# Keys and probabilities in block order, eight heads to a move, and new engine orders in a four-stage attention kernel

## The chip, the cores and the metric

The kernel runs on one core of a Trainium2 chip. The metric is the time of one execution in device microseconds (us); each figure for the kernel before or after is the median of several executions. One execution is also recorded by the hardware profiler, and every row below is from that record.

## The reference

The input `x` has 16 batches of 128 tokens with 128 channels, and each batch has a context of 120 rows of 64. Four modules follow each other: `L0`, `L1` and `L3` are one attention each over the context, and `L2` is a decoder of six layers with 16 heads of 64. Nearly all the time goes into `L2`:

```
for each of 6 layers, for each of 16 batches:
    tn = layernorm(t);  t = t + softmax(mask(q(tn) k(tn)^T / 8)) v(tn) @ sa_ow + sa_ob      # 16 heads, 128 x 128
    tn = layernorm(t);  t = t + softmax(mask(q(tn) k(ctx)^T / 8)) v(ctx) @ ca_ow + ca_ob    # 16 heads, 128 x 120
    tn = layernorm(t);  t = t + relu(tn @ w1 + b1) @ w2 + b2
```

Everything is float32. The order of the keys within a softmax row does not matter to the result as long as scores, mask and values agree on it.

## The kernel before

**Phases.** `front` computes `L0` and `L1` and multiplies the cross-attention weights of all layers together ahead of time; `decoder` computes `L2`; `l3` computes `L3`. The decoder's 96 items (layer by layer, batch by batch) run through a software pipeline: one loop body, a *step*, works on several items at once. Every engine has its own list of calls in the step, written out by hand, and walks it strictly in order; the argument of a call says which item it is on, so `sa_scores(2, 0)` is group 2 of item n and `ca_project(-3)` belongs to item n-3. Semaphores carry the dependences between engines (`need`, `held`). Most steps run as a hardware loop; at the changes of layer the list of SP (the engine that issues transfers) is unrolled, since it loads the next layer's weights there.

**One attention.** The 16 heads go in four groups of four (`NG`, `GH`). For a group, TensorE (PE) makes the scores (`sa_scores`, `ca_scores`, line 1147), VectorE (DVE) adds the mask and takes the minimum (`masks`, line 1587), ScalarE (ACT) takes exponentials and sums (`exps`, line 1355), DVE takes reciprocals (`sa_over`, `ca_over`), and GpSimd (POOL) multiplies (`sa_norm` line 1468, `ca_norm` line 1473). The probabilities must then stand with keys on the partitions. DVE turns 32x32 blocks (`turn_blocks`, line 1616), and a *move* of four DMAs on SP's queue puts the four partition quarters of `blocks` into the four block columns of `pT` (`sa_move` line 997, `ca_move` line 1003). PE multiplies `pT` with the values (`sa_outputs` line 1171, `ca_outputs` line 1181), and the output projection sums over heads (`sa_project`, `ca_project`, line 1187).

The turning reads every fourth key, so that block row and move together give the keys back in their order:

```
nc.vector.transpose(blocks[g % 2][:, :, :, :],
                    probs[g % 2][:, :, :].rearrange("q h (c j) -> q j h c", j=BLK))
...
for i in range(BLK):
    sp.dma_start(pT[g % 2][:, i, :, :], blocks[g % 2][32 * i:32 * i + 32, :, :, :]).then_inc(pT_in[g], 16)
```

`ca_move` does the same with 30 source rows and 120 destination partitions. Two buffers of `blocks` and `pT` alternate between groups, so a move waits until the outputs of two groups earlier have been multiplied.

**Around it.** A layer norm is `stats` (DVE), `rstd` (POOL, lines 1442 and 1444), `centre` (DVE, line 1571), `turn` (PE, line 1097), `affine` (ACT, line 1335) and then the projections (line 1112). `sa_add`, `ca_add` and `ff_add` (DVE) write the residual rows. PSUM banks are shared in a fixed order of users (`s_users`, `pv_users`, `pj_users` and so on): a user waits until the one before it has been copied out.

Of the kernel before, what the change touches and what calls it, by code (L numbers as in the profile page):

```python
# [25 lines left out]
I32 = mybir.dt.int32  # L26
# [10 lines left out]
NG = 4  # L37
GH = H // NG
BLK = S // 32
MOVED = 16 * BLK  # L40
# [466 lines left out]
def front(nc, a, sb, sem, banks, t_all, ctxT, ctx_all, ident, started, ahead):  # L507


    with ExitStack() as ctx:  # L510
# [25 lines left out]
        with nc.Block() as block:  # L536
            @block.sync
            def _(sp):
# [11 lines left out]
                sp.dma_start(ahead.sa_mask[:, :, :].bitcast(I32), a["mask_BxSxS_ik0"].rearrange("b q k -> q b k")).then_inc(mask_in, 16)  # L550
                sp.dma_start(ahead.ca_mask[:, :, :].bitcast(I32), a["mask_Bx1xS2_if1"].rearrange("b o k -> o b k").to_broadcast([S, B, SC])).then_inc(mask_in, 16)
# [151 lines left out]
def decoder(nc, a, sb_, sem_, banks, t_all, ctxT, ctx_all, ident, started, ahead, l3_weights):  # L703
    with ExitStack() as ctx:
# [23 lines left out]
        probs = [buf(f"probs{i}", [S, GH, S]) for i in range(2)]  # L728
        c_masked = [buf(f"c_masked{i}", [S, GH, SC]) for i in range(2)]
        c_probs = [buf(f"c_probs{i}", [S, GH, S]) for i in range(2)]  # L730


        blocks = [buf(f"blocks{i}", [S, BLK, GH, 32]) for i in range(2)]
        c_blocks = [buf(f"c_blocks{i}", [S, BLK, GH, 32]) for i in range(2)]


        pT = [buf(f"pT{i}", [S, BLK, GH, 32]) for i in range(2)]
        c_pT = [buf(f"c_pT{i}", [S, BLK, GH, 32]) for i in range(2)]

# [23 lines left out]
        sa, ca, ff = Norm("sa"), Norm("ca"), Norm("ff")  # L763
# [16 lines left out]
        class Weight:  # L780


            def __init__(self, name, used):
# [16 lines left out]
        s_users = ((0, masked_done[0], 0),  # L800
                    (1, masked_done[1], 0),
                    (2, masked_done[2], 0),
                    (3, masked_done[3], 0))

        cs_users = ((0, cmasked_done[0], -2),
                    (1, cmasked_done[1], -2),
                    (2, cmasked_done[2], -2),
                    (3, cmasked_done[3], -2))

        pv_users = (("sa_outputs1", oT_ready[1], -1),  # L810
                    ("sa_outputs2", oT_ready[2], -1),
                    ("sa_outputs3", oT_ready[3], -1),
                    ("sa_turn", sa.tnT_ready, 1),
                    ("sa_outputs0", oT_ready[0], 0))

        cpv_users = (("ca_outputs1", coT_ready[1], -3),
                    ("ca_outputs2", coT_ready[2], -3),
                    ("ca_outputs3", coT_ready[3], -3),
                    ("ff_turn", ff.tnT_ready, -3),
                    ("ca_outputs0", coT_ready[0], -2),  # L820
                    ("ca_turn", ca.tnT_ready, -1))

        pj_users = ((("query0", q_ready[0], 0),
                    ("ca_query0", cq_ready[0], -2),
                    ("value0", v_ready[0], 0),
                    ("sa_project", sa_out, -1),
                    ("up", hid_ready, -3),
                    ("key0", k_ready[0], 1)),
                    (("ca_query1", cq_ready[1], -2),
                    ("key1", k_ready[1], 0),  # L830
                    ("query1", q_ready[1], 0),
                    ("ca_project", ca_out, -3),
                    ("value1", v_ready[1], 0),
                    ("down", ff_out, -3)))
# [60 lines left out]
        with nc.Block() as block:  # L895
            @block.sync
            def _(sp):
# [74 lines left out]
                def body(n, at):  # L972
# [26 lines left out]
                    def ca_move(g, k):  # L999
                        need(cblocks_ready[g], k)  # L1000
                        need(cpv_done[(g - 2) % NG], k if g >= 2 else k - 1)
                        for i in range(BLK):
# [3 lines left out]
                    next_layer(load_q, w_q[0], 0, 0)  # L1006
                    next_layer(load_down, w_down, -4)
                    if live(n, -3):
                        ca_move(2, -3)
                    arrived(w_up, -4)  # L1010
                    arrived(w_b1, -4)
                    next_layer(load_cq, w_cq[1], -2, 1)
                    if live(n, -3):
                        ca_move(3, -3)
                    arrived(w_k[0], 0)
                    arrived(w_q[0], 0)
                    arrived(w_down, -4)
                    next_layer(load_cq, w_cq[0], -2, 0)
                    next_layer(load_cob, w_cob, -3)
                    if live(n, -1):  # L1020
                        sa_move(2, -1)
                    arrived(w_cq[1], -2)
                    next_layer(load_k, w_k[1], 0, 1)
                    next_layer(load_sob, w_sob, -1)
                    if live(n, -1):
                        sa_move(3, -1)
                    arrived(w_cq[0], -2)
                    arrived(w_cob, -3)
                    next_layer(load_v, w_v[0], 0, 0)
                    next_layer(load_q, w_q[1], 0, 1)  # L1030
                    if live(n, 0):
                        sa_move(0, 0)
                    arrived(w_k[1], 0)
# [735 lines left out]
```

## Time and profile before

| | |
|---|---|
| Time of 3 executions | 2930.28 to 2938.72 us, median 2932.72 us |
| The profiled execution | 2927.74 us, of which span on the core 2925.8 us |
| TensorE clock granted, mean | 0.944 of full speed |
| Busy share: PE, DVE, ACT, POOL | 86%, 76%, 63%, 42% |
| DMA engines busy, mean | about 32% |

The span runs from the first to the last instruction. The page's count of busy time leaves out instructions that issue DMAs, so SP has no share in the table; its queue is seen only in the timeline. A busy share is an average over the whole span, and says little about which wait ends last in a step.

### The profile page before, as it was taken

How to read it: one execution, taken by the hardware profiler on the slowest of the kernel's cores; microseconds unless marked ns; L12 is line 12 of the kernel's file. 1: busy time of each engine (PE TensorE's matmuls, PEld its weight loads, DVE VectorE, ACT ScalarE, POOL GpSimd, SP SyncE). 2: the span in 40 equal slices, each digit the busy share in tenths (PEclk: the TensorE clock that was granted, in tenths of full speed). 3: DMA queues.
4: the chain of work that ended last, by engine and by line, in shares of the span. 5: the costliest groups of instructions: out<-in, count | busy, mean ns of one | idle time of the engine just before them, and what ended most of it. 6: DMA issues, size and time to landing. Idle time of an engine off the chain costs nothing. (4 is left out here: it accounts for less than half of the span.)

```text
span 2925.8 us, 80454 instructions
## 1 busy us (share of the span) xinstructions
PE 2522.2 (86%) x21328; PEld 1990.3 (68%) x21328; DVE 2224.6 (76%) x9882; ACT 1853.2 (63%) x7641; POOL 1225.8 (42%) x2058
## 2 busy tenths in 40 slices
PE   7689889888888989888888888889888888888877
PEld 6567667676676767667676766767676676666655
DVE  3578888778877778788777887777787777878764
ACT  2376676666766666676666766666676666666642
POOL 1344444344444434444444444444344444444431
PEclk9899999899999989999989999999999989999986
DMA  6523333333223333222333232333222333332320
GB/s 151 121 71 74 75 75 74 104 83 77 73 70 78 96 90 75 73 72 73 94 89 82 73 76 72 89 87 86 72 72 73 78 97 86 76 75 69 76 62 26
DMA packets 486940, 235.08 MB, mean 80 GB/s; under 512 B 68093, under 2 KB 478821, under 8 KB 486885
## 3 DMA queue, kind: packets, MB, share of 16 engines
q1 hardware_dynamic: 486804, 233.98, 32.2%
q10 hardware_dynamic: 80, 0.49, 0.1%
q8 instruction: 19, 0.31, 0.0%
q14 instruction: 37, 0.30, 0.0%
HBM read 31.89 MB, written 1.05 MB: 11 GB/s over the span
## 5 line engine op out<-in xcount | busy, mean ns | idle before, releaser
L1468 POOL TENSOR_TENSOR L_probs<-L_probs,L_part 128x512 f32<-128x512 f32 x384 | 399.3, 1040 | 592.5 <-DVE L_part L1607 592.5
L1355 ACT ACTIVATE L_probs<-L_masked,L_least 128x128 f32<-128x128 f32 x1536 | 594.9, 390 | 49.7 <-DVE L_blocks L1616 45.9
L1355 ACT ACTIVATE L_c_probs<-L_c_masked,L_c_least 128x120 f32<-128x120 f32 x1536 | 582.2, 383 | 4.1 <-DVE L_c_blocks L1616 4.1
L1616 DVE STREAM_TRANSPOSE L_blocks<-L_probs 128x512 f32<-128x512 f32 x384 | 425.5, 1108 | 163.9 <-DMA L_pT<-L_blocks 159.4
L1473 POOL TENSOR_TENSOR L_c_probs<-L_c_probs,L_c_part 128x480 f32<-128x480 f32 x384 | 378.8, 986 | 232.8 <-DVE L_c_part L1611 226.8
L1587 DVE CUSTOM_DVE_ANT_0 L_c_masked<-bank,L_ca_mask_now 128x120 f32<-128x120 f32 x1536 | 342.2, 279 | 146.8 <-PE bank L1147 70.2
L1171 PE MATMUL bank<-L_pT,L_v 128*64 128x128 f32 x3072 | 266.7, 298 | 202.6 <-DMA L_pT<-L_blocks 202.4
L1616 DVE STREAM_TRANSPOSE L_c_blocks<-L_c_probs 128x512 f32<-128x512 f32 x384 | 426.1, 1110 | 1.0 <-DMA L_c_pT<-L_c_blocks 0.8
L1587 DVE CUSTOM_DVE_ANT_0 L_masked<-bank,L_sa_mask_now 128x128 f32<-128x128 f32 x1536 | 348.9, 282 | 36.6 <-PE bank L1147 36.4
L1171 PEld LDWEIGHTS bank<-L_pT,L_v 128*64 128x64 f32 x3072 | 181.7, 145 | 284.9 <-DMA L_pT<-L_blocks 246.2
L1181 PE MATMUL bank<-L_c_pT,L_ctx_vals 120*64 120x256 f32 x1536 | 253.3, 408 | 130.9 <-DMA L_c_pT<-L_c_blocks 130.8
L1330 ACT ACTIVATE L_oT<-bank 128x256 f32<-128x256 f32 x192 | 72.6, 378 | 404.2 <-PE bank L1171 404.2
L1442 POOL TENSOR_SCALAR L_ff_ve<-L_ff_mv 128x1 f32<-128x1 f32 x96 | 21.2, 221 | 703.0 <-DVE L_ff_mv L1554 703.0
L1147 PEld LDWEIGHTS bank<-L_keys_now,L_cqT 64*128 64x128 f32 x3072 | 219.8, 202 | 114.1 <-issue 111.1
L1355 ACT ACTIVATION_READ_ACCUMULATOR L_c_probs<-L_c_masked,L_c_least 128x1 f32 x1536 | 291.7, 190 | 0.0
L1355 ACT ACTIVATION_READ_ACCUMULATOR L_probs<-L_masked,L_least 128x1 f32 x1536 | 289.5, 188 | 0.0
L1147 PE MATMUL bank<-L_keys_now,L_cqT 64*128 64x120 f32 x3072 | 285.0, 308 | 1.9 <-ACT L_cqT L1330 1.7
L1147 PE MATMUL bank<-L_kT,L_qT 64*128 64x128 f32 x3072 | 267.8, 293 | 2.1 <-ACT L_qT L1330 2.1
L1187 PE MATMUL bank<-L_co,L_c_oT 128*128 128x128 f32 x1536 | 256.5, 335 | 0.8 <-issue 0.8
L1187 PEld LDWEIGHTS bank<-L_co,L_c_oT 128*128 128x128 f32 x1536 | 236.0, 243 | 16.3 <-issue 10.0
L1147 PEld LDWEIGHTS bank<-L_kT,L_qT 64*128 64x128 f32 x3072 | 203.4, 188 | 63.4 <-issue 37.9
L1112 PE MATMUL bank<-L_sa_tnT,L_wq 128*128 128x128 f32 x1536 | 225.3, 291 | 14.6 <-issue 4.8
(161 smaller groups left out, 4747.5 us busy)
## 6 DMA issues: line engine op xcount, KB each, us to landing
L_pT<-L_blocks SPq DMA_DIRECT2D x1536, 64.0 KB, 2.2
L_c_pT<-L_c_blocks SPq DMA_DIRECT2D x1536, 60.0 KB, 2.3
comb_q<-in_caqT SPq DMA_DIRECT2D x6, 512.0 KB, 3.9
comb_o<-in_L_xattn_ca_ow SPq DMA_DIRECT2D x6, 512.0 KB, 5.7
L_cq<-L_cq_all SPq DMA_DIRECT2D x12, 256.0 KB, 2.4
L_sa_wo<-in_L_xattn_sa_ow SPq DMA_DIRECT2D x6, 512.0 KB, 3.6
L_co<-L_co_all SPq DMA_DIRECT2D x6, 512.0 KB, 3.0
L_w<-in_L_xattn_ff_w SPq DMA_DIRECT2D x12, 256.0 KB, 2.9
```

The lines of the kernel that those rows point to most:

```text
L1112: last = nc.tensor.matmul(out[:, j * S:(j + 1) * S], weights[:, c * 128:(c + 1) * 128], rhs, start=True, stop=True)
L1147: last = nc.tensor.matmul(bank[e][:, j * w:(j + 1) * w], queries[rows, p, :], keys(rows, p), start=True, stop=True)
L1171: last = nc.tensor.matmul(pv_b[e * D:(e + 1) * D, (j // 2) * S:(j // 2 + 1) * S], v[:, h * D:(h + 1) * D], pT[g % 2][:, :, j, :], start=Tr ...
L1181: last = nc.tensor.matmul(cpv_b[e * D:(e + 1) * D, 0:2 * S], ctx_vals[:, :], pairs[:, e], start=True, stop=True)
L1187: last = nc.tensor.matmul(bank[:, 0:E], oT[:, p, :], wo[:, p, :], start=(p == 0), stop=(p == NP - 1))
L1330: need, lambda out, in_, scale=1.0: nc.scalar.activation(out, in_, ACT.Copy, scale=scale))
L1355: last = nc.scalar.activation(probs[g % 2][:, j, 0:w], masked[g % 2][:, j, :], ACT.Exp, bias=least[:, h:h + 1], scale=-1.0, accum_out=tota ...
L1442: nc.gpsimd.tensor_scalar(st.ve[:, :], st.mv[:, 1:2], LN_EPS, None, ALU.add).then_inc(st.ve_done, 1)
L1468: nc.gpsimd.tensor_tensor(probs[g % 2][:, :, :], probs[g % 2][:, :, :], bcast(part[:, g * GH:(g + 1) * GH], [S, GH, S]), ALU.mult).then_in ...
L1473: nc.gpsimd.tensor_tensor(c_probs[g % 2][:, :, 0:SC], c_probs[g % 2][:, :, 0:SC], bcast(c_part[:, g * GH:(g + 1) * GH], [S, GH, SC]), ALU. ...
L1587: last = nc.vector.tensor_tensor_reduce(out=masked[g % 2][:, j, :], in0=bank[j % 2][:, (j // 2) * w:(j // 2 + 1) * w], in1=mask[:, :], sca ...
L1616: nc.vector.transpose(blocks[g % 2][:, :, :, :], probs[g % 2][:, :, :].rearrange("q h (c j) -> q j h c", j=BLK)).then_inc(ready[g], 1)
```

## The change

Five edits come together. (1) Masks and context are laid out on the host, and the keys of self-attention by a second transpose with a permuted identity, so that scores come out with keys in block order: all keys j, j+4, j+8, ... of one block beside each other. (2) The turning then reads runs of 32 (or 30, in rows of 32) contiguous values. (3) `blocks` and `pT` hold two groups, and one move carries eight heads: 4 DMAs with 1 KB runs, two moves for each attention, 16 DMAs an item where there were 32. Both moves use 32 source rows and 128 partitions. (4) `sa_turn` makes two transposes, and its `affine` copies 256 columns where it copied 128. (5) All five engines get new lists of calls, and the orders of the PSUM users follow them.

```diff
-        blocks = [buf(f"blocks{i}", [S, BLK, GH, 32]) for i in range(2)]
+        blocks = [buf(f"blocks{i}", [S, BLK, GM * GH, 32]) for i in range(MOVES)]
...
-                    def sa_move(g, k):
-
-                        need(blocks_ready[g], k)
-                        need(pv_done[(g - 2) % NG], k if g >= 2 else k - 1)
-                        for i in range(BLK):
-                            sp.dma_start(pT[g % 2][:, i, :, :], blocks[g % 2][32 * i:32 * i + 32, :, :, :]).then_inc(pT_in[g], 16)
+                    def sa_move(i, k):
+
+                        need(blocks_ready[GM * i + GM - 1], k)
+                        need(pv_done[GM * i + GM - 1], k - 1)
+                        for b in range(BLK):
+                            sp.dma_start(pT[i][:, b, :, :], blocks[i][32 * b:32 * b + 32, :, :, :]).then_inc(pT_in[i], 16)
...
-                            sp.dma_start(c_pT[g % 2][0:SC, i, :, :], c_blocks[g % 2][32 * i:32 * i + SC // 4, :, :, :]).then_inc(cpT_in[g], 16)
+                            sp.dma_start(c_pT[i][:, b, :, :], c_blocks[i][32 * b:32 * b + 32, :, :, :]).then_inc(cpT_in[i], 16)
...
-                        nc.tensor.transpose(bank[:, 0:S], st.z[:, :], ident[:, :]).then_inc(st.turned, 1)
+                        last = nc.tensor.transpose(bank[:, 0:S], st.z[:, :], ident[:, :])
+                        if st is sa:
+                            last = nc.tensor.transpose(bank[:, S:2 * S], st.z[:, :], ident_blocks[:, :, :].rearrange("p j c -> p (j c)"))
+                        last.then_inc(st.turned, 1)
...
-                        project_T(wk, sa.tnT[:, :], pj[i], i, k_done[i])
+                        project_T(wk, tn_blocks, pj[i], i, k_done[i])
...
+                    def norm(g, probs, part, w, ready):
+                        these = probs[g % 2][:, :, :, 0:w]
+                        over = part[:, g * GH:(g + 1) * GH].unsqueeze(2).unsqueeze(3).to_broadcast([S, GH, BLK, w])
+                        nc.gpsimd.tensor_tensor(these, these, over, ALU.mult).then_inc(ready[g], 1)
...
-                        nc.vector.transpose(blocks[g % 2][:, :, :, :],
-                                            probs[g % 2][:, :, :].rearrange("q h (c j) -> q j h c", j=BLK)).then_inc(ready[g], 1)
+                        nc.vector.transpose(blocks[g // GM][:, :, g % GM * GH:(g % GM + 1) * GH, :],
+                                            probs[g % 2][:, :, :, :].rearrange("q h j c -> q j h c")).then_inc(ready[g], 1)
```

The first place is SP's queue in the hardware loop: every row is a run of DMAs with their destination, source and partitions x 1 x elements. Before, one step issues eight runs of four:

```order
L1003 DMA L2_c_pT0<-L2_c_blocks0 120x1x128 x4
L1003 DMA L2_c_pT1<-L2_c_blocks1 120x1x128 x4
L997 DMA L2_pT0<-L2_blocks0 128x1x128 x4
L997 DMA L2_pT1<-L2_blocks1 128x1x128 x4
L997 DMA L2_pT0<-L2_blocks0 128x1x128 x4
L1003 DMA L2_c_pT0<-L2_c_blocks0 120x1x128 x4
L1003 DMA L2_c_pT1<-L2_c_blocks1 120x1x128 x4
L997 DMA L2_pT1<-L2_blocks1 128x1x128 x4
L1065 REGISTER_ALU
L1065 COMPARE_AND_BRANCH
```

The same place of the changed kernel, from one step's first run to its branch:

```order
L1004 DMA L2_pT1<-L2_blocks1 128x1x256 x4
L1010 DMA L2_c_pT1<-L2_c_blocks1 128x1x256 x4
L1004 DMA L2_pT0<-L2_blocks0 128x1x256 x4
L1010 DMA L2_c_pT0<-L2_c_blocks0 128x1x256 x4
L1064 REGISTER_ALU
L1064 COMPARE_AND_BRANCH
```

There are half as many DMAs, each with runs twice as long, and self- and cross-attention alternate.

The second place is PE's list from `ca_project` (the row that reads `L_co`) to `ff_turn` (the row that reads `L_ff_z`) and what follows. Before:

```order
L1187 MATMUL bank<-L_co,L_c_oT 128x128 x8
L1171 MATMUL bank<-L_pT,L_v 64x128 x4
L1147 MATMUL bank<-L_keys_now,L_cqT 128x120 x4
L1147 MATMUL bank<-L_kT,L_qT 128x128 x4
L1187 MATMUL bank<-L_sa_wo,L_oT 128x128 x8
L1097 MATMUL bank<-ident,L_ff_z 128x128
```

The changed kernel, in the same stretch:

```order
L1098 MATMUL bank<-L_ident_blocks,L_sa_z 128x128
L1189 MATMUL bank<-L_sa_wo,L_oT 128x128 x8
L1189 MATMUL bank<-L_co,L_c_oT 128x128 x8
L1114 MATMUL bank<-L_sa_tnT,L_wk 128x128 x4
L1149 MATMUL bank<-L_keys_now,L_cqT 128x120 x4
L1114 MATMUL bank<-L_sa_tnT,L_wq 128x128 x4
L1096 MATMUL bank<-ident,L_ff_z 128x128
```

Between `ca_project` and `ff_turn` stood an outputs group, two groups of scores and `sa_project`; now `key(0, 1)`, `ca_scores(3, -2)` and `query(0, 1)` stand there, and `sa_project` has moved ahead. The first row is the transpose that is new.

The third place is POOL's list behind the reciprocal root of the feed-forward norm (`L_ff_rstd`). Before:

```order
L1442 TENSOR_SCALAR L_ff_ve<-L_ff_mv 128x1
L1444 TENSOR_TENSOR L_ff_rstd<-L_ff_ve,L_mhalf 128x1
L1473 TENSOR_TENSOR L_c_probs<-L_c_probs,L_c_part 128x4x120
L1451 ISA
L1451 TENSOR_TENSOR L_ff_tb<-t_all,L_b 128x128
```

The changed kernel:

```order
L1447 TENSOR_SCALAR L_ff_ve<-L_ff_mv 128x1
L1449 TENSOR_TENSOR L_ff_rstd<-L_ff_ve,L_mhalf 128x1
L1487 ISA
L1487 COPY L_keys_now<-ctxT 128x120
L1447 TENSOR_SCALAR L_ca_ve<-L_ca_mv 128x1
L1449 TENSOR_TENSOR L_ca_rstd<-L_ca_ve,L_mhalf 128x1
L1473 TENSOR_TENSOR L_probs<-L_probs,L_part 128x512
```

A normalisation of a whole group followed the root before; now a short copy and the root of the cross-attention norm follow it.

## Rows read from the trace of the kernel before

**Rows 1.** The page, busy time: engine, us, share of the span, instructions.

```profile
PE 2522.2 (86%) x21328; PEld 1990.3 (68%) x21328; DVE 2224.6 (76%) x9882; ACT 1853.2 (63%) x7641; POOL 1225.8 (42%) x2058
```

**Rows 2.** One step: length, busy PE, PEld, DVE, ACT, POOL, clock, DMA share.

```profile
880.06:907.26 27.20, 23.78 (x219) 18.68 (x215) 22.35 (x102) 18.78 (x79) 12.43 (x22) 1.00 0.30 75
```

**Rows 3.** Waits of PE in that step: us, times, longest.

```profile
PE bank L1171 <- DMA L_pT<-L_blocks: 2.1, 1, 2.1
...
PE bank L1181 <- DMA L_c_pT<-L_c_blocks: 1.2, 2, 1.0
```

**Rows 4.** Timeline of SP's queue in that step: start, us, line.

```profile
880.44 7.28 SPq L1003 DMA_DIRECT2D L_c_pT<-L_c_blocks  x8
887.83 7.83 SPq L997 DMA_DIRECT2D L_pT<-L_blocks  x12
895.76 8.62 SPq L1003 DMA_DIRECT2D L_c_pT<-L_c_blocks  x8
904.48 2.52 SPq L997 DMA_DIRECT2D L_pT<-L_blocks  x4
```

**Rows 5.** Both move lines: ns to issue one (min/median/max), then c_pT's landing times.

```profile
L997 SPq DMA_DIRECT2D L_pT<-L_blocks x1536: 542/603/799, 127.7 to 2821.7; - x192
...
L1003 SPq DMA_DIRECT2D L_c_pT<-L_c_blocks x1536: 847/867/1612, 169.3 to 2867.9; - x192
...
DMA to landing us min/median/max: 2.3/2.3/4.1
```

**Rows 6.** The once-a-step mask copy on POOL, then its seventh instance in the timeline.

```profile
L1491 POOL COPY L_sa_mask_now<-L_sa_mask x96: 289/289/291, 114.4 to 2780.9; 128x128 f32 x90, 128x128 f32<-128x128 f32 x6
...
261.94 0.29 POOL L1491 COPY L_sa_mask_now<-L_sa_mask 128x128 f32 x1
```

**Rows 7.** One step at a change of layer, columns as in Rows 2.

```profile
1507.45:1537.43 29.98, 26.54 (x219) 21.05 (x215) 22.48 (x102) 18.82 (x79) 12.44 (x23) 0.89 0.35 93
```

**Rows 8.** Groups by form: count, busy us, mean ns of one, idle before.

```profile
L1355 ACT ACTIVATE L_probs<-L_masked,L_least 128x128 f32<-128x128 f32 x1536 | 594.9, 390 | 49.7 <-DVE L_blocks L1616 45.9 <-DVE L_least L1587 3.8
...
L1616 DVE STREAM_TRANSPOSE L_blocks<-L_probs 128x512 f32<-128x512 f32 x384 | 425.5, 1108 | 163.9 <-DMA L_pT<-L_blocks 159.4 <-POOL L_probs L1468 4.5
L1468 POOL TENSOR_TENSOR L_probs<-L_probs,L_part 128x512 f32<-128x512 f32 x384 | 399.3, 1040 | 592.5 <-DVE L_part L1607 592.5
...
L1571 DVE TENSOR_SCALAR L_ff_z<-t_all,L_ff_mv,L_ff_rstd 128x128 f32 x90 | 84.7, 941 | 13.4 <-issue 12.5
...
L1542 DVE COPY L_kT<-bank 128x512 f32<-128x512 f32 x96 | 66.6, 694 | 8.2 <-PE bank L1112 8.1
...
L1571 DVE TENSOR_SCALAR L_ca_z<-t_all,L_ca_mv,L_ca_rstd 128x128 f32 x90 | 28.4, 315 | 0.0
...
L1097 PE MATMUL bank<-ident,L_sa_z 128*128 128x128 f32 x96 | 26.3, 274 | 8.4 <-DVE L_sa_z L1571 8.4
...
L428 POOL TENSOR_TENSOR t_all<-front_tb_z,L_beta 128x512 f32<-128x512 f32 x4 | 5.1, 1280 | 0.3
```

**Rows 9.** Timeline of PE in the next step, four calls that follow each other.

```profile
909.09 1.06 PE L1112 MATMUL bank<-L_sa_tnT,L_wk 128*128 128x128 f32 x8
910.08 0.71 PE L1147 MATMUL bank<-L_kT,L_qT 64*128 64x128 f32 x8
910.63 0.61 PE L1147 MATMUL bank<-L_keys_now,L_cqT 64*128 64x120 f32 x8
911.16 0.66 PE L1171 MATMUL bank<-L_pT,L_v 128*64 128x128 f32 x8
```

**Rows 10.** Timeline of that step from `ca_project` to `ff_turn`: PE, POOL, DVE.

```profile
920.05 2.05 PE L1187 MATMUL bank<-L_co,L_c_oT 128*128 128x128 f32 x16
...
924.43 0.99 POOL L1473 TENSOR_TENSOR L_c_probs<-L_c_probs,L_c_part 128x480 f32<-128x480 f32 x1
...
924.56 0.94 DVE L1571 TENSOR_SCALAR L_ff_z<-t_all,L_ff_mv,L_ff_rstd 128x128 f32 x1 [0.18 <-issue]
...
925.60 0.29 PE L1097 MATMUL bank<-ident,L_ff_z 128*128 128x128 f32 x1
```

**Rows 11.** Waits of PE for moves over the whole decoder: us, times, longest.

```profile
PE bank L1171 <- DMA L_pT<-L_blocks: 202.4, 97, 2.7
...
PE bank L1181 <- DMA L_c_pT<-L_c_blocks: 122.2, 186, 2.9
```

More of the change, by code:

```diff
@@ L1005, in body, with ca_move @@
+                    def ca_move(i, k):
+                        need(cblocks_ready[GM * i + GM - 1], k)
+                        need(cpv_done[GM * i + GM - 1], k - 1)
+                        for b in range(BLK):
+                            sp.dma_start(c_pT[i][:, b, :, :], c_blocks[i][32 * b:32 * b + 32, :, :, :]).then_inc(cpT_in[i], 16)
                     next_layer(load_k, w_k[0], 0, 0)
                     next_layer(load_q, w_q[0], 0, 0)
+                    next_layer(load_k, w_k[1], 0, 1)
@@ L1241, in body @@
                     if live(n, 0):
-                        value(0, 0)
-                    if live(n, -2):
-                        ca_scores(1, -2)
-                    if live(n, 0):
-                        query(1, 0)
-                    if live(n, -3):
-                        ca_outputs(3, -3)
-                    if live(n, -1):
-                        sa_outputs(2, -1)
+                        sa_scores(3, 0)
                     if live(n, -2):
@@ L1253, in body @@
                     if live(n, -3):
-                        ca_project(-3)
-                    if live(n, -1):
-                        sa_outputs(3, -1)
-                    if live(n, -2):
-                        ca_scores(3, -2)
-                    if live(n, 0):
-                        sa_scores(2, 0)
-                    if live(n, -1):
-                        sa_project(-1)
-                    if live(n, -3):
-                        ff_turn(-3)
+                        ca_outputs(3, -3)
                     if live(n, 0):
@@ L1268, in body @@
                         sa_turn(1)
+                    if live(n, -1):
+                        sa_project(-1)
                     if live(n, -3):
-                        feed_up(-3)
-                    if live(n, 0):
-                        sa_scores(3, 0)
+                        ca_project(-3)
+                    if live(n, 1):
+                        key(0, 1)
                     if live(n, -2):
-                        ca_outputs(0, -2)
+                        ca_scores(3, -2)
+                    if live(n, 1):
+                        query(0, 1)
+                    if live(n, -3):
+                        ff_turn(-3)
                     if live(n, 0):
@@ L1277, in body @@
                     if live(n, 1):
-                        key(0, 1)
+                        key(1, 1)
+                    if live(n, -3):
+                        feed_up(-3)
+                    if live(n, -1):
+                        ca_turn(-1)
+                    if live(n, 1):
+                        sa_scores(0, 1)
+                    if live(n, 0):
+                        sa_outputs(1, 0)
+                    if live(n, -2):
+                        ca_outputs(0, -2)
+                    if live(n, -1):
+                        ca_query(0, -1)
                     if live(n, -3):
                         feed_down(-3)
+                    if live(n, 1):
+                        sa_scores(1, 1)
                     if live(n, -1):
-                        ca_turn(-1)
+                        ca_scores(0, -1)
+                    if live(n, 1):
+                        query(1, 1)
+                    if live(n, -2):
+                        ca_outputs(1, -2)
                 run(pe, body)
@@ L1626, in ca_blocks @@
                         held(cprobs_ready[g], k)
-                        landed = k if g >= 2 else k - 1
-                        hold(dve, cpT_in[(g - 2) % NG], moved[landed])
+                        hold(dve, cpT_in[g // GM], moved[k - 1])
                         turn_blocks(c_probs, c_blocks, g, cblocks_ready)
```

421 lines of the change are left out of this document (204 added, 217 removed).

## The prediction

> **What bounds the kernel now.** I began with the busy shares. PE leads with 86% [rows 1], which would leave at most 14% to win, but the share says nothing on what its idle time waits for. So I took the decoder step by step. In an ordinary step of 27.20 us PE is busy 23.78 us at clock 1.00, DVE 22.35, ACT 18.78, POOL 12.43 [rows 2]; nobody is full, so something else sets the length. PE's waits name it: 2.1 + 1.2 = 3.3 of its 3.42 idle us are spent in front of `pT` and `c_pT`, on moves [rows 3].
>
> A late move can mean a late turning or a late issue. SP's timeline decides: in this one step its four stretches of issuing take 7.28 + 7.83 + 8.62 + 2.52 = 26.25 of 27.2 us, and each begins about 0.1 us after the one before ends [rows 4]. The queue never rests. One `pT` transfer costs SP 0.603 us and one `c_pT` transfer 0.867 us [rows 5], so 16 of each are 23.5 us, before gaps and a short wait. SP issues as fast as it can all the time, and **SP's issuing sets the step**; PE, with 23.8 us of work, is the second bound close behind it.
>
> Over the kernel: the mask copy that POOL makes once a step comes 96 times; from its seventh at 261.9 to the last at 2780.9 lie 89 steps, 28.30 us each [rows 6]. That is 1.10 us above the ordinary step, 98 us in all. It is lost around the five changes of layer, where SP also loads weights: a step there takes 29.98 us, and since the clock falls to 0.89 after long waits, PE's same work takes 26.54 us in place of 23.78 [rows 7].
>
> **The change, part by part.**
>
> *Moves.* 16 DMAs a step in place of 32. A DMA of 128 partitions and 32 source rows costs 0.603 us to issue [rows 5]; that is the form of all 16 now. The run is twice as long, which no row prices for this pair: below, 0.603 each gives 9.6 us a step; above, the dearer 0.867 gives 13.9 us. I take 9.6, since partitions and source rows are those of the cheaper row. Either way SP has over 10 us to spare and no longer bounds anything. The landing, 2.3 us [rows 5], grows a little: the DMA engines are busy 0.30 of 27.2 us [rows 2], 8.2 us for 32 transfers, 0.26 us each; doubled runs add between 0 and 0.26 us. I count 2.6.
>
> *Does the longer wait for eight heads show?* A move now waits for its second group's turning. The longest loop runs from `sa_scores(1)` over the second group to `sa_outputs(0)` and back on PE's list. It costs: scores, cross scores and query, 0.55 + 0.53 + 0.99 [rows 9]; the query copy 0.69; four exponentials of 0.39; a reciprocal of four columns, less than the 0.32 of a centring; normalisation, 1.04 to 1.28; turning, at most 1.11 [rows 8]; three issues and a landing, 4.4; then nine calls on PE, none above 0.99, at most 8.9. Together 20.3 us, against a step of about 25: some 4.6 us are spare, so I cost the wait at nothing. If this cover goes, PE stands in front of `sa_outputs(0)`.
>
> *PE's own work.* It stays at 23.78 us, plus one transpose of 0.27 us [rows 8], partly hidden by its neighbours (0.15 to 0.27); I take 0.2. The wider `affine` lies on ACT, which has 18.78 us of work: between 0 and 0.44 us more, hidden.
>
> *New waits in PE's list.* Two places are tight. First, `query(0, 1)` writes the bank that `key(0, 1)` filled, and only one cross scores call of 0.53 us [rows 9] stands between them, while a copy of that size takes 0.69 [rows 8]: 0.2 us with its start. Second, `ff_turn`. Today it starts 3.50 us after `ca_project` ends (922.10 to 925.60 [rows 10]); in between come add, stats, root and centring. The new list puts two projections and a scores call there, 0.99 + 0.53 + 0.99 = 2.51 us [rows 9]. If the chain keeps its length, PE waits 0.99 us. But 0.62 us of it is a centring of 0.94 us where the same form takes 0.32 for cross-attention [rows 8]: today it begins 0.13 us after a normalisation on POOL and ends with it [rows 10], and now a copy of 0.29 us [rows 6] stands there instead. So the wait lies between 0.37 and 0.99; I take 0.6.
>
> On this the Trainium skill (SBUF — State Buffer, "SBUF: two separate sides") says that VectorE and GpSimd share a port pair, and that whoever starts first holds it for a whole instruction. By that rule the centring would take 0.32 plus at most 0.29 us and the wait would be at most 0.66 us; by the row as it stands, 0.99 us. The trace agrees with it here, in that 0.94 us ends within 0.1 us of POOL's 0.99 us. The rule also speaks against the new lists: the cross-attention centring now stands beside a normalisation of 1.04 us.
>
> *Turning.* 8 turnings a step, 1.11 us each for 512 values a partition, read four apart; a contiguous copy of 512 takes 0.69 [rows 8]. No row shows a contiguous turning: between 0.69 and 1.11, that is 0 to 3.3 us a step off DVE. I take 0.69, as size and reading are those of that row; DVE then has 19.0 us. It lies beside PE, so it adds no gain of its own, but a DVE of 22.35 us would leave little room.
>
> Here the Trainium skill (same page, "Door 1: The DMA port swizzle") states that SBUF has lines of 16 bytes and that each access on a new line pays. Four float32 apart is a new line each time, so by the rule the penalty goes; by the bare row it might stay. The 1.11 against 0.69 us fit it, but show no contiguous turning.
>
> *Normalisation.* Same values, in 16 short runs: 1.04 us now, 1.28 for POOL's dearest operand pattern of that size [rows 8]; at 1.28 POOL has 14.4 us, hidden.
>
> **Sum.** An ordinary step: 23.78 + 0.2 + 0.2 + 0.6, and 0.12 for the idle time of today that is no move, 24.9 us. At changes of layer SP's spare time takes in the loads, and without waits above 2 us the clock should stay at its upper level; of the 98 us I leave 15. So 89 x (28.30 - 24.9) - 15 = 288 us. The profiled execution took 2927.7 us, so 2640; the median of the runs lies 5 us above it, so **2645 us**. As a check, PE's waits for moves are 202.4 + 122.2 = 325 us in all [rows 11]; the gain stays below what removing every one of them would bring.
>
> **Rivals.**
> 1. *PE alone, no new waits.* The tight places open because the lists drift: a step of 23.78 + 0.27 = 24.05, changes of layer free: 89 x 4.25 = 378, so 2554 us. For it: before, the real step kept close to the queue's own sum, with hardly a wait beside it. Against: `ff_turn`'s chain is data, not order. Chance 0.15.
> 2. *The edit of the turning does nothing, and DVE shares the bound.* Turnings stay at 1.1, the centring beside the normalisation adds 0.6: 23.0 us of work. DVE now idles 4.85 us a step, in front of PE's and DMA's results [rows 2]; if about 3 of it stay, the step is 26.2, and half of the loss at changes of layer stays too: 89 x 2.1 - 49 = 138, so 2795 us; with 2.3 us idle the step is 25.3, and with 30 us lost 89 x 3.0 - 30 = 237, so 2696 us: the case spans 2696 to 2795. For it: DVE's idle time today is nearly all waiting for others in its list. Against: the rows on reading. Chance 0.22.
> 3. *Slower: POOL becomes the bound.* The normalisation walks 16 runs with a twice-broadcast factor in place of 4. Place: `norm` on POOL, eight times a step. POOL needs 28.3 us only if each costs (28.30 - 12.43) / 8 + 1.02 = 3.0 us, three times today's; from there on the kernel is slower, and at 3.5 us it takes 89 x 4 = 356 us more, 3289 us. For it: no row has this pattern. Against: the worst pattern shown costs 1.28. Chance 0.04.
> 4. *No change.* A new stall of just 3.3 us a step somewhere: 2932 us, chance 0.02. The remaining chance, 0.57, is my forecast.
>
> **Range and chances.** The bounds of the unknown terms (0.15 to 0.27, 0.37 to 0.99, 0 to 50 us at changes of layer) put the step between 24.62 and 25.36 us and my forecast between 2605 and 2720 us. To leave out no more than 2 in 10 the range goes down to rival 1 and into rival 2: 2550 to 2765. About 0.3% is what a measurement of this kernel can tell from no change; cases of faster hold 0.94, same 0.02, slower 0.04.
>
> **What would show it.** Right: SP's queue issues some 10 us a step and mostly waits for DVE; PE's waits for `pT` and `c_pT` nearly vanish, and its largest one stands before the transpose of `L_ff_z`; mask copies come 24 to 25.5 us apart, at changes of layer too; turnings take about 0.7 us; the mean clock rises above 0.97. Wrong: PE waits in front of moves again (the wait for eight heads counts), DVE above 90% busy, or a normalisation well above 1.3 us. A landing above some 7 us would also break it.

## The result and the profile after

The changed kernel takes 2451.6 us, median of 4 executions (2451.1 to 2456.6), against 2931.5 us before: a ratio of 0.836, 95% interval 0.8345 to 0.838. The profiled execution took 2451.11 us, its span 2449.2 us. It is faster, as forecast, but by 480 us and not by 288: 2645 us was forecast, and 2451.6 lies below the range of 2550 to 2765.

The page of the kernel after, busy time and granted clock in 40 slices:

```profile
PE 2352.8 (96%) x21424; PEld 1916.1 (78%) x21424; DVE 1888.5 (77%) x9786; ACT 1868.6 (76%) x7737; POOL 1237.6 (51%) x2059
...
PEclk9899999999999999999999999999999999999986
```

PE was busy 86% of the span [rows 1] and is now at 96%. Windows of one ordinary step and of 89 steps, from the seventh mask copy to the last (length, busy PE, PEld, DVE, ACT, POOL, clock, DMA share):

```profile
1008.02:1031.37 23.35, 23.09 (x219) 18.86 (x218) 18.90 (x100) 18.96 (x82) 12.58 (x23) 1.00 0.40 90
237.75:2315.28 2077.53, 2054.63 (x19227) 1677.53 (x19226) 1681.38 (x8898) 1686.98 (x7033) 1117.92 (x1871) 1.00 0.42 99
```

Both rows say the same: 2077.53 / 89 = 23.34 us a step, PE idle 0.26 us of it, clock 1.00. The steps at changes of layer [rows 7] are no longer to be told from the others. SP's timeline in that step, beside [rows 4], and the issue times of both move lines, beside [rows 5]:

```profile
1008.02 2.51 SPq L1010 DMA_DIRECT2D L_c_pT<-L_c_blocks  x4
1014.35 2.51 SPq L1004 DMA_DIRECT2D L_pT<-L_blocks  x4
1017.87 2.49 SPq L1010 DMA_DIRECT2D L_c_pT<-L_c_blocks  x4
1027.05 2.50 SPq L1004 DMA_DIRECT2D L_pT<-L_blocks  x4
```
```profile
L1004 SPq DMA_DIRECT2D L_pT<-L_blocks x768: 542/604/1914, 128.2 to 2345.9; - x192
...
DMA to landing us min/median/max: 2.5/2.7/4.4
```

10.0 us of 23.35 are issuing; the queue stands still in between. PE's groups by form (count, busy us, mean ns of one, idle before and what ended most of it):

```profile
L1149 PE MATMUL bank<-L_keys_now,L_cqT 64*128 64x120 f32 x3072 | 253.2, 283 | 0.9 <-DVE L_c_least L1595 0.5 <-DVE L_cqT L1550 0.2
...
L1183 PE MATMUL bank<-L_c_pT,L_ctx_vals 120*64 120x256 f32 x1536 | 244.3, 396 | 4.9 <-DMA L_c_pT<-L_c_blocks 3.4 <-ACT L_ca_tnT L1337 1.0 <-issue 0.6
L1114 PE MATMUL bank<-L_sa_tnT,L_wq 128*128 128x128 f32 x1536 | 221.2, 287 | 16.5 <-ACT L_kT L1332 3.6 <-issue 0.3
L1134 PE MATMUL bank<-L_wv,L_sa_tnT 128*128 128x512 f32 x384 | 216.1, 645 | 0.0
...
L1096 PE MATMUL bank<-ident,L_ff_z 128*128 128x128 f32 x96 | 31.6, 329 | 18.1 <-DVE L_ff_z L1579 7.6
```

The 325 us of waits for moves [rows 11] are down to 3.4. What is left are the two tight places that the prediction named. Taken over all steps, 16.5 / 96 = 0.17 us stand in front of `query(0, 1)` and 18.1 / 96 = 0.19 us in front of `ff_turn`; but 3.6 of the 16.5 us and 7.6 of the 18.1 are a few long waits while the pipeline fills and empties. In the ordinary step shown above they are 0.14 and 0.11 us:

```profile
1006.57 1.95 PE L1189 MATMUL bank<-L_co,L_c_oT 128*128 128x128 f32 x16
1008.35 1.06 PE L1114 MATMUL bank<-L_sa_tnT,L_wk 128*128 128x128 f32 x8
1009.34 0.71 PE L1149 MATMUL bank<-L_keys_now,L_cqT 64*128 64x120 f32 x8
1010.19 1.13 PE L1114 MATMUL bank<-L_sa_tnT,L_wq 128*128 128x128 f32 x8
1011.43 0.33 PE L1096 MATMUL bank<-ident,L_ff_z 128*128 128x128 f32 x1
```

The groups that answer to [rows 8]:

```profile
L1473 POOL TENSOR_TENSOR L_probs<-L_probs,L_part 128x512 f32<-128x512 f32 x384 | 399.5, 1040 | 309.2 <-DVE L_part L1615 309.2
...
L1624 DVE STREAM_TRANSPOSE L_blocks<-L_probs 128x512 f32<-128x512 f32 x384 | 248.3, 683 | 0.6 <-POOL L_probs L1473 0.6
...
L1579 DVE TENSOR_SCALAR L_ca_z<-t_all,L_ca_mv,L_ca_rstd 128x128 f32 x90 | 89.6, 996 | 0.0
L1579 DVE TENSOR_SCALAR L_ff_z<-t_all,L_ff_mv,L_ff_rstd 128x128 f32 x90 | 36.9, 409 | 49.7 <-POOL L_ff_rstd L1449 49.7
L1337 ACT ACTIVATE L_sa_tnT<-bank,L_norm_b,L_norm_g 128x256 f32<-128x256 f32 x96 | 52.7, 549 | 10.7 <-PE bank L1098 10.7
```

The turning fell from 1108 to 683 ns, the normalisation stayed at 1040, and the two centrings changed places: `L_ff_z` from 941 to 409 ns, `L_ca_z` from 315 to 996.

### The profile page after: what moved, and what is told of

Its sections match the earlier page's. It is cut to its first block and busy times, and to the rows that moved or that the text cites. A ratio compares the mean times of both kernels' runs of the same rounds, so it can differ in the third digit from the quotient of the medians.

```text
span 2449.2 us, 79197 instructions
## 1 busy us (share of the span) xinstructions
PE 2352.8 (96%) x21424; PEld 1916.1 (78%) x21424; DVE 1888.5 (77%) x9786; ACT 1868.6 (76%) x7737; POOL 1237.6 (51%) x2059
## 5 line engine op out<-in xcount | busy, mean ns | idle before, releaser
L1473 POOL TENSOR_TENSOR L_probs<-L_probs,L_part 128x512 f32<-128x512 f32 x384 | 399.5, 1040 | 309.2 <-DVE L_part L1615 309.2
L1114 PEld LDWEIGHTS bank<-L_ca_tnT,L_cq 128*128 128x128 f32 x1536 | 195.2, 193 | 82.8 <-issue 82.5
L1624 DVE STREAM_TRANSPOSE L_c_blocks<-L_c_probs 128x512 f32<-128x512 f32 x384 | 255.3, 682 | 2.1 <-POOL L_c_probs L1473 2.0
L1149 PE MATMUL bank<-L_keys_now,L_cqT 64*128 64x120 f32 x3072 | 253.2, 283 | 0.9 <-DVE L_c_least L1595 0.5
L1173 PE MATMUL bank<-L_pT,L_v 128*64 128x128 f32 x3072 | 248.9, 283 | 1.8 <-DVE L_oT L1550 1.0
L1624 DVE STREAM_TRANSPOSE L_blocks<-L_probs 128x512 f32<-128x512 f32 x384 | 248.3, 683 | 0.6 <-POOL L_probs L1473 0.6
L1114 PE MATMUL bank<-L_sa_tnT,L_wq 128*128 128x128 f32 x1536 | 221.2, 287 | 16.5 <-ACT L_kT L1332 3.6
L1149 PEld LDWEIGHTS bank<-L_keys_now,L_cqT 64*128 64x128 f32 x3072 | 202.3, 187 | 30.7 <-issue 17.7
L1114 PEld LDWEIGHTS bank<-L_sa_tnT,L_wq 128*128 128x128 f32 x1536 | 187.2, 192 | 42.6 <-issue 31.6
L1114 PE MATMUL bank<-L_sa_tnT,L_wk 128*128 128x128 f32 x1536 | 215.1, 283 | 4.7 <-ACT L_sa_tnT L1337 4.7
L1134 PE MATMUL bank<-L_wv,L_sa_tnT 128*128 128x512 f32 x384 | 216.1, 645 | 0.0
L1114 PE MATMUL bank<-L_ca_tnT,L_cq 128*128 128x128 f32 x1536 | 214.5, 283 | 0.0
```

The lines of the kernel that those rows point to most:

```text
L1114: last = nc.tensor.matmul(out[:, j * S:(j + 1) * S], weights[:, c * 128:(c + 1) * 128], rhs, start=True, stop=True)
L1134: nc.tensor.matmul(pj[i][:, :], tn_rows, wv[:, i * 512:(i + 1) * 512], start=True, stop=True).then_inc(v_done[i], 1)
L1149: last = nc.tensor.matmul(bank[e][:, j * w:(j + 1) * w], queries[rows, p, :], keys(rows, p), start=True, stop=True)
L1173: last = nc.tensor.matmul(pv_b[e * D:(e + 1) * D, (j // 2) * S:(j // 2 + 1) * S], v[:, h * D:(h + 1) * D], pT[g // GM][:, :, g % GM * GH + ...
L1473: nc.gpsimd.tensor_tensor(these, these, over, ALU.mult).then_inc(ready[g], 1)
L1624: nc.vector.transpose(blocks[g // GM][:, :, g % GM * GH:(g % GM + 1) * GH, :], probs[g % 2][:, :, :, :].rearrange("q h j c -> q j h c")).t ...
```

## The experiments

Twelve runs, each beside the kernel before on the same chip (2934 to 2938 us); the ratio is to that kernel. Step lengths are from the mask copies, as medians of the ordinary steps. e7 leaves a part of the computation out; all others compute the whole.

| run | us | ratio, 95% interval | ordinary step |
|---|---|---|---|
| e1 before, cross moves in 128 partitions | 2532.5 | 0.861 to 0.8655 | 23.85 |
| e2 before, block order | 2978.0 | 1.012 to 1.017 | 28.2 and 29.8 in turn |
| e10 both of these | 2488.1 | 0.8454 to 0.8493 | 23.39 |
| e4 after, 32 DMAs | 2669.9 | 0.9074 to 0.9116 | 25.15 |
| e5 after, 32 DMAs, old cross form | 3148.1 | 1.070 to 1.075 | 30.74 (28.4 to 33) |
| e9 after, old lists | 3493.1 | 1.185 to 1.192 | 33 to 35 |
| e3 after, strided turning | 2529.7 | 0.8596 to 0.8648 | 24.14 |
| e8 after, one POOL call moved | 2504.7 | 0.8512 to 0.8554 | 23.93 |
| e7 after, half of the value product | 2379.0 | 0.8078 to 0.8114 | 22.49 |
| e6 after, strided key reads | 2585.9 | 0.8786 to 0.8823 | 24.75 |
| e11 after, two affines | 2441.9 | 0.8295 to 0.8335 | 23.23 |
| e12 e11 and two places in the lists | 2426.4 | 0.8241 to 0.8278 | 23.07 |

### e1: only the form of the cross moves

```diff
-sp.dma_start(c_pT[g % 2][0:SC, i, :, :], c_blocks[g % 2][32 * i:32 * i + SC // 4, :, :, :])...
+sp.dma_start(c_pT[g % 2][:, i, :, :], c_blocks[g % 2][32 * i:32 * i + 32, :, :, :])...
```

> The kernel before, with one line changed: the 16 cross moves of a step take 32 source rows and 128 partitions in place of 30 and 120; all else, 32 DMAs, strided turning and the old orders, stays. Theory 1 (SP's issuing alone held the kernel before): if the dearer issue goes with the form, 32 x 0.603 = 19.3 us of issuing a step, about 20 with its gaps, is below PE's 23.1 to 23.8, so the step falls from 27.2 to 23.5 to 24.5 us and the time to 2470 to 2600 us; SP waits some 4 us a step for DVE. Rival (the strided turning or the old orders hold it too): the step stays above 25.5 us, 2690 us or more, with PE still waiting over 2 us a step in front of pT or c_pT. If the 0.867 us belong to the destination and not to the form, nothing changes: about 2932 us.

2532.5 us: one line gives 401 us of the 480. The issue times of the line and one step:

```profile
L1003 SPq DMA_DIRECT2D L_c_pT<-L_c_blocks x1536: 542/603/1780, 174.7 to 2471.6; - x192
```
```profile
1051.29:1075.11 23.82, 23.45 (x217) 18.70 (x215) 22.14 (x102) 18.64 (x79) 12.43 (x22) 1.00 0.36 88
```

The dearer issue belonged to the form (867 to 603 ns), and with 19.3 us of issuing SP bounds no longer. DVE's 22.1 us, strided turning and old lists included, let PE come to 98% of the step. The rival falls.

### e2 and e10: the block order alone, and on top of e1

```diff
-nc.vector.transpose(blocks[g % 2][:, :, :, :], probs[g % 2][:, :, :].rearrange("q h (c j) -> q j h c", j=BLK))...
+nc.vector.transpose(blocks[g % 2][:, :, :, :], probs[g % 2][:, :, :, :].rearrange("q h j c -> q j h c"))...
```
(with the layouts of masks and context, the second transpose and the wide affine that go with it)

> The kernel before with the block order alone: masks, context and keys in block order, second transpose, contiguous turning; 32 DMAs a step and the old orders stay. Theory 1 (SP's issuing sets the step): SP still has 26.25 us to issue, so the step stays at 27.0 to 27.4 us and the time within 1% of 2932 us, although the turning falls to 0.68 us. Rival (DVE's turning was on the path that set the step): 8 x 0.43 = 3.4 us a step less on DVE show, in full 89 x 3.4 = 303 us, about 2630 us; a third of it would still be 2830 us.

2978.0 us, 1.5% slower, a little outside the 1% of theory 1; the rival falls. A shorter turning gives nothing while the queue sets the step. SP's timeline in one such step:

```profile
318.19 7.39 SPq L1006 DMA_DIRECT2D L_c_pT<-L_c_blocks  x8
325.68 7.79 SPq L1000 DMA_DIRECT2D L_pT<-L_blocks  x12
333.75 10.84 SPq L1006 DMA_DIRECT2D L_c_pT<-L_c_blocks  x8
344.69 2.51 SPq L1000 DMA_DIRECT2D L_pT<-L_blocks  x4
```

The first eight transfers of the cross moves go out in 7.39 us; the third stretch takes 10.84, against 8.62 before [rows 4], because SP stands in front of a turning inside it (its waits for `L_c_blocks` are 241.7 us, 181.5 before). Why the shorter turning comes later there stays open; the clock was 0.88 in this step, and PE's calls longer with it.

> The kernel before with the two edits that ran apart: cross moves in the 128-partition form (alone 2532.5 us) and the block order with its contiguous turning (alone 2978.0 us); still 32 DMAs a step of four heads each and the old orders. Theory 1 (once SP does not bound, the shorter turning takes DVE off the second place, and PE bounds): 2440 to 2480 us, as the kernel after, so the orders and the 16 moves in place of 32 add nothing that these two do not give. Rival a (the new orders, or moves of eight heads, are needed for the last part): 2500 to 2540 us, as with the cross moves alone. Rival b (the block order costs PE its 46 us wherever it is): 2550 to 2590 us.

2488.1 us, between theory 1 and rival a: the ordinary step is 23.39 us, nearly that of the kernel after.

```profile
1031.97:1055.36 23.39, 23.39 (x218) 18.85 (x218) 19.37 (x101) 18.95 (x80) 12.44 (x22) 1.00 0.37 90
```

Its 89 steps average 23.61 us, with 24 to 25.5 at changes of layer, where SP has weights to load between 19.3 us of moves. The 37.4 us of span between e10 and after are 89 x 0.264 = 23.5 in the steps, some 19 of them at changes of layer, 14.9 in filling the pipeline (seventh mask copy at 252.62 against 237.75 us), less 1.0 at the end. So the block order is worth 44 us once SP is free, and costs 44 while it is not.

### e4, e5 and e9: moves of eight heads without their partners

```diff
-sp.dma_start(pT[i][:, b, :, :], blocks[i][32 * b:32 * b + 32, :, :, :])...
+for h in (0, GH):
+    sp.dma_start(pT[i][:, b, h:h + GH, :], blocks[i][32 * b:32 * b + 32, :, h:h + GH, :])...
```

> The kernel after with each move split into eight DMAs of four heads, all in the 128-partition form: 32 x 0.603 = 19.3 us of issuing a step in place of 10.0; layouts, turning and the new orders stay. It tells apart what gives the last 36 us between the kernel before with the two small edits (2488 us: ordinary steps of 23.39 us, but up to 25.2 us at changes of layer, and a slower filling of the pipeline) and the kernel after. Theory 1 (the orders give them; below PE's 23.1 us the number of DMAs is free): 2449 to 2462 us, steps of 23.3 to 23.4 us at changes of layer too. Rival (SP's spare time gives them, which only 16 DMAs leave for the weight loads): steps above 24 us at changes of layer again, 2470 to 2495 us.

> The kernel after with each move split into eight DMAs of four heads, and the cross moves in the 30-row form of 120 partitions: 32 DMAs a step as before, 16 x (0.603 + 0.867) = 23.5 us of issuing and some gaps, 24.2 to 26 us in all; layouts, turning and orders are those of after. Theory 1 (the queue was the only thing that mattered): SP bounds again; the step is 25 to 26.5 us and the time 2600 to 2750 us, with PE waiting in front of pT and c_pT. Rival (the new orders hide most of the issuing): the step stays within 23.35 to 24 us, 2451 to 2510 us.

> The kernel after with the call lists of the kernel before on every engine; moves of eight heads, 16 DMAs a step, stand where the second group's moves stood before. Beside the run with the new lists and 32 DMAs (2669.9 us) and the one with the old lists and 32 DMAs of four heads (2488.1 us) it completes the square of lists and moves. Theory 1 (a move of eight heads makes the first group's outputs wait for the second group's turning, and only the new lists cover that): PE waits one to four us a step in front of pT or c_pT, 2520 to 2850 us. Rival (the old lists have that cover too, as the prediction's loop of 20.3 us says): 2440 to 2490 us, and at changes of layer SP's spare time keeps the steps at 23.4 us.

Both theories of each were far off: 2669.9, 3148.1 and 3493.1 us. SP's timeline in e4, and its waits for the self-attention turning over the whole run (us, times, longest):

```profile
1013.73 5.07 SPq L1005 DMA_DIRECT2D L_pT<-L_blocks  x8
1019.22 5.07 SPq L1012 DMA_DIRECT2D L_c_pT<-L_c_blocks  x8
1024.40 5.07 SPq L1005 DMA_DIRECT2D L_pT<-L_blocks  x8
1029.57 5.08 SPq L1012 DMA_DIRECT2D L_c_pT<-L_c_blocks  x8
1038.59 1.84 SPq L1005 DMA_DIRECT2D L_pT<-L_blocks  x3
```
```profile
SPq L1005 <- DVE L_blocks L1626: 373.8, 105, 7.2
```

The four moves take 20.3 us, less than PE's work, yet the step is 25.2: once a step SP stands 3.9 us (1034.65 to 1038.59) in front of the turning of all eight heads, and then serves the moves one behind another. SP's list is in order, so its 20.3 us and that wait add up, to 24.9 us with the gaps in this step; in e5 the issuing is 24.6 and the step 30.7. With half the DMAs each move is out in 2.5 us, and PE no longer sees the wait. With the old lists (e9) it does, although SP has only 10 us to issue. Waits of PE in e9:

```profile
PE bank L1183 <- DMA L_c_pT<-L_c_blocks: 364.2, 156, 6.0
PE bank L1173 <- DMA L_pT<-L_blocks: 326.1, 192, 5.8
```

These waits, 690 us in all, are about two thirds of what e9 loses against e10; the granted clock, 0.87 in its steps, makes PE's calls longer as well.

So the runs are: old lists 2488 with 32 DMAs in moves of four heads (e10) and 3493 with 16 in moves of eight (e9); with the new lists, moves of eight heads take 2670 with 32 DMAs (e4) and 2452 with 16. Moves of eight heads pay here only with the new lists and half the DMAs. The new lists with moves of four heads were not run, so what the lists give alone is not shown.

### e3: the strided turning again

```diff
-probs[g % 2][:, :, :, :].rearrange("q h j c -> q j h c")
+probs[g % 2][:, :, :, :].rearrange("q h b c -> q h (b c)").rearrange("q h (c j) -> q j h c", j=BLK)
```
(and natural order of keys, masks and context; exponentials and normalisation go back to that order too, and take the same 390 and 1040 ns for `L_probs`)

> The kernel after with the natural order of keys again, so that each turning reads four apart (1.11 us in place of 0.68); 16 DMAs, the new orders, the second transpose (its result unused) and the wide affine stay. Theory 1 (PE sets the step, DVE has room): DVE goes from 18.9 to about 22.3 of 23.35 us a step, and the time stays within 2451 to 2515 us. Rival (DVE shares the bound, rival 2 of the prediction): DVE idles about 3 us a step for others in its list, the step is 25.3 us or more, 2620 us or more, with PE waiting in front of pT and c_pT.

2529.7 us, between the two. The turning is back at 1098 and 1092 ns, DVE has 21.72 us in a step of 24.12, and PE waits for DVE, not for moves:

```profile
PE bank L1173 <- DVE L_oT L1550: 53.7, 95, 1.0
PE bank L1096 <- DVE L_ff_z L1579: 31.6, 94, 2.5
```

The contiguous turning keeps 0.8 us a step here. A busy DVE alone is not the reason: in e1 it is busy 22.14 of 23.82 us and PE hardly waits. With the new lists PE does wait for it, as the two rows show. With strided turnings they and the moves of eight heads gain nothing (e1 2532.5, e3 2529.7 us), with contiguous ones 36 us (e10 2488.1, after 2451.6).

### e8: the normalisation beside the centring

The `if live(...)` in front of each call is left out here:

```diff
 rstd(ff, -3)
+sa_norm(3, 0)
 set_keys(-1)
 rstd(ca, -1)
-sa_norm(3, 0)
```

> The kernel after with one call moved in POOL's list: the normalisation sa_norm(3) goes ahead of set_keys and the second root, so that it stands beside the centring of the feed-forward norm again, as in the kernel before. Theory 1 (VectorE and GpSimd hold each other up at shared operands, so the centring of 0.41 us becomes the 0.94 us of before, and PE waits for it before the transpose of L_ff_z): that wait grows from 0.19 us a step by 0.5 to 0.6, 2490 to 2510 us. Rival (the centring's length came from its own operands or list): 2445 to 2458 us, the centring stays near 0.41 us.

2504.7 us, as theory 1 has it. The two centrings change back, and PE's wait is there:

```profile
L1579 DVE TENSOR_SCALAR L_ff_z<-t_all,L_ff_mv,L_ff_rstd 128x128 f32 x90 | 89.6, 995 | 50.0 <-POOL L_ff_rstd L1449 50.0
L1579 DVE TENSOR_SCALAR L_ca_z<-t_all,L_ca_mv,L_ca_rstd 128x128 f32 x90 | 31.2, 347 | 30.7 <-issue 30.7
```
```profile
PE bank L1096 <- DVE L_ff_z L1579: 71.8, 94, 2.5
```

Whichever centring starts beside POOL's normalisation of 1.04 us takes about 1.0 us. The same cost is free on `L_ca_z` and 53 us of the kernel on `L_ff_z`.

### e7: half of the value product left out

```diff
-nc.tensor.matmul(pj[i][:, :], tn_rows, wv[:, i * 512:(i + 1) * 512],
+nc.tensor.matmul(pj[i][:, 0:256], tn_rows, wv[:, i * 512:i * 512 + 256],
```

> The kernel after with half of PE's value product left out: each of its matmuls computes 256 of its 512 columns, so half of v is never renewed. All that the other engines do stays. Theory 1 (PE's work alone sets the step): eight matmuls of 0.78 us a step lose about half, some 1.6 to 3.0 us by what each really takes at 512 columns, so 2190 to 2330 us, unless another engine becomes the bound on the way (DVE has 18.9 us of 23.35). Rival (a loop over several engines holds the step together with PE): the waits on PE take up what the matmuls leave, 2400 us or more.

2379.0 us. The expectation had the work wrong: there are four such matmuls a step, of 645 ns, and they fell to 432, so 0.85 us of work went. The step fell by 0.85 us:

```profile
1030.68:1053.17 22.49, 22.23 (x219) 18.85 (x218) 18.82 (x100) 18.95 (x81) 12.56 (x22) 1.00 0.41 93
```

All of it comes through, so PE's list sets the step of the kernel after, with the 0.26 us of waits that stand in it.

### e6, e11 and e12: less work for PE

e6 leaves the second transpose out and lets the key projection read four apart; e11 lets ACT make the order instead:

```diff
-last = nc.tensor.transpose(bank[:, S:2 * S], st.z[:, :], ident_blocks[:, :, :].rearrange("p j c -> p (j c)"))
...
+last = nc.scalar.activation(st.tnT[:, S:2 * S].rearrange("p (j c) -> p j c", j=BLK),
+                            bank[:, 0:S].rearrange("p (c j) -> p j c", j=BLK), ACT.Identity, ...)
```

> The kernel after without the second transpose: the key projection reads the one turned copy with a stride of four in its moving operand, and the affine copies 128 columns again. Theory 1 (PE sets the step, and a matmul pays nothing for a strided moving operand): PE's step shrinks by the 0.11 us from start to start of the second transpose, 96 x 0.11 = 10.6 us: 2438 to 2446 us. Rival (PE pays for the stride): the key projections, 2 x 1.06 us a step, grow; by a tenth already the gain is gone, 2460 us or more.

2585.9 us: the rival, and far beyond a tenth.

```profile
L1110 PE MATMUL bank<-L_sa_tnT,L_wk 128*128 128x128 f32 x1536 | 391.6, 411 | 4.5 <-ACT L_sa_tnT L1333 4.5
```

A matmul with a contiguous moving operand takes 283 ns, with a stride of four floats 411; for 16 of them that is 2.05 us a step more. The step grew by 1.41, although the 0.11 us of the transpose went.

> The kernel after without the second transpose, but with the keys' order made by ACT: a second affine of 128 columns reads the one turned bank four apart and writes it contiguously, so the key projection's moving operand is contiguous. Theory 1 (PE sets the step; ACT, with 19.0 of 23.35 us, has 3.6 us between the transpose and the key projection): PE saves the 0.11 us from start to start of the second transpose, 96 x 0.11 = 11 us, 2437 to 2446 us. Rival (ACT's 0.3 to 0.5 us more delay the exponentials and PE waits for them): 2450 to 2490 us.

> The run before this one (two affines) with two places in the lists changed: PE's sa_outputs(0, 0) stands ahead of query(0, 1) in place of behind ff_turn, and ACT's ff_affine ahead of its query copy. The key copy and the chain from ca_project to ff_turn get some 0.65 us more. Theory 1 (the 0.17 us in front of query(0, 1) and the 0.19 us in front of ff_turn are the only waits left on PE): both go, 96 x 0.25 to 0.36 us, so 24 to 35 us below the two affines alone, about 2405 to 2425 us. Rival (a new wait takes their place, in front of feed_up on the affine or of sa_outputs(0) on its move): 2435 us or more.

e11: 2441.9 us, the 0.11 us a step. e12 (`sa_outputs(0, 0)` ahead of `query(0, 1)` on PE, `ff_affine` ahead of the query copy on ACT): 2426.4 us, **1% below the kernel after and the fastest here that computes the whole**. It gave 15 us of the 24 to 35: both old waits went (16.7 and 18.2 us in e11, 1.2 and 5.9 in e12), and a new one came, in front of `feed_up`, where its rival looked for it.

```profile
PE bank L1207 <- ACT L_qT L1328: 29.3, 92, 0.5
```

`feed_up` now waits for the bank that the later query copy still reads. The query copy ahead of the affine again, with PE's new order kept, was not tried.

## Where the prediction was right, and where it failed

The bound, the direction and most of the parts were right; the size was not. 2451.6 us lies 98 us below the low end of the range, and the step came out shorter than even rival 1 had it.

**SP's issuing sets the step: right.** e1 frees SP by one line and the step falls to PE's. The Trainium skill (DMA: Bandwidth & Descriptors, "Why a DMA increments its semaphore by 16 and not by 1") says that a transfer runs on the largest number of engines up to 16 that divides the outermost sizes of both sides, and that the issuing sequencer writes what is missing to 16 itself. By that rule 120 and 30 give 15 and an extra write, 128 and 32 give 16 and none. The issue times part along the same line, 867 against 603 ns; that the write is what costs, no run here shows.

**Moves: right.** 10.0 us a step against 9.6, landing 2.7 against 2.6. **The wait for eight heads costs nothing: right for this kernel, for a narrower reason.** The loop had 4.6 us to spare by the prediction's sum. e4 shows that 2.5 us more for each move use it up, and e9 that the old lists do not have that cover.

**The step that failed is PE's own work, "It stays at 23.78 us".** It is 23.09 with the second transpose in it, 0.89 us below the 23.98 that were counted. Three things make this up.

First, busy time read from a step in which PE waits is more than PE's work. e1 changes nothing on PE and has 23.45 us. The single matmuls did not get shorter: in the step of [rows 2] and in e1's, the outputs (`L_pT`) take 282 ns each and the cross scores 289. But a call overlaps the start of the next one, and in front of a wait it runs out alone. Here are two calls that follow each other, in the step of [rows 2] and in e1:

```profile
883.93 0.66 PE L1171 MATMUL bank<-L_pT,L_v 128*64 128x128 f32 x8
885.54 0.65 PE L1181 MATMUL bank<-L_c_pT,L_ctx_vals 120*64 120x256 f32 x4 [0.95 <-DMA L_c_pT<-L_c_blocks]
```
```profile
1031.30 0.66 PE L1171 MATMUL bank<-L_pT,L_v 128*64 128x128 f32 x8
1031.79 0.60 PE L1181 MATMUL bank<-L_c_pT,L_ctx_vals 120*64 120x256 f32 x4
```

Without the wait the second starts 0.49 us after the first; with it, the first counts 0.66 us as busy. Around its three waits the step of [rows 2] lost most of the 0.33 us so.

Second, the new transpose costs 0.11 us from start to start (1028.01 to 1028.12), not 0.2. Third, the new lists: the remaining 0.47 us are mostly the two out projections, now back to back. From start to start `sa_project` and `ca_project` take 1.79 and 1.78 us, in e1 1.89 and 1.98.

A step at a lower clock would mislead further. In the 27.2 us from 922.2 us on, outputs and cross scores take 319 and 329 ns, but the granted clock is 0.92: after a wait of 2.09 us that ends at 945.46 it stands at 0.50 of full speed, 1.2 in place of 2.4 GHz. After the wait of 2.1 us in the step of [rows 2] it stayed at 1.00. So the prediction's "waits above 2 us" is no limit that these rows show.

**The two waits were taken at 0.2 and 0.6 us and are 0.14 and 0.11.** The chain of `ff_turn` kept the length of the lower bound: from the end of `ca_project` (1006.57 + 1.95 = 1008.52) to 1011.43 it takes 2.91 us, against 3.50 - 0.62 = 2.88. But PE fills 2.80 us of that and not 2.51: the wait in front of `query(0, 1)` lies in the same stretch, and the query runs out in front of the second wait. The prediction added the two waits as if each stood by itself, so even its lower bound of 0.37 was too high. The centring is 0.41 us with a short copy for a neighbour, and e8 puts the price of the old neighbour, the normalisation, at 0.59 us a step.

With the 0.12 us of other idle time, idle was counted at 0.92 us and is 0.26. Work and idle together, unrounded, made the step 1.56 us shorter than 24.9: 89 x 1.56 = 139 us of the miss.

**Changes of layer** were left 15 us and cost none. e10 shows how near that was: with 19.3 us of issuing they cost some 19. **Start, filling and end** were put at nothing, without a reason, in a sum that counted 89 steps: there the span shrank by 35 us (2.8 up to the first mask copy, 21.4 to the seventh, 11.0 after the last). 139 + 15 + 35 = 189 us, the distance from 2640 to 2451.

**Turning: size right, "it adds no gain of its own" wrong.** 0.683 us against 0.69, but e3 loses 78 us without it. Rival 2 had the mechanism; its price, 2696 to 2795 us, was too high, since DVE in e3 idles 2.4 us a step and not 3, and PE has less work. (Its upper step was also mis-added: 23.0 and 3 give 26.0 us and not 26.2, so 2777 us.) The rule of 16-byte lines (the Trainium skill, SBUF — State Buffer, "Door 1: The DMA port swizzle") now has its run, and the trace agrees: contiguous 683, strided 1092 to 1108 ns. **Normalisation, affine, POOL: right**: 1040 ns, 0.11 us more on ACT, POOL 12.58 us a step; rival 3 falls. Rival 1, "PE alone", comes nearest to what happened, but PE had less work than it assumed too.

## What to carry to other kernels

When a queue or a neighbour makes the leading engine wait, its busy time in such a step is more than its work. Add up the work from start to start of calls that follow each other without a wait, at full clock, and count filling and end apart from the steps. Waits that lie in one stretch are not added. Price each transfer's form before its count: here a 128-partition form in place of 120 was five sixths of the gain, in one line. Fewer, larger transfers can need a new order: moves of eight heads cost 1000 us in the old lists, and 180 us in the new ones while each still went out as eight DMAs, both against 2488 us.

## What the runs showed of the hardware that was not expected

- A float32 matmul pays for a strided moving operand: 411 ns in place of 283 at 128 x 128 with a stride of four floats (e6). ACT, reading the same stride from the bank in PSUM, pays nothing that shows: 442 ns for the strided affine, 440 for the plain one (e11, medians).
- DVE's centring of 128 values takes 0.32 to 0.41 us, and 0.94 to 1.00 us where a POOL normalisation of 1.04 or 0.99 us stands beside it, whichever of the two centrings that is (before, after, e8).
